# Loading index words in pieces, pacing a row gather and clearing sums bank by bank in a graph layer

## The chip, the cores and the metric

The kernel runs on one core of a Trainium2 chip. The metric is the device time of one execution in microseconds; the time before is the median of three runs. Five engines work side by side: TensorE (PE, matrix products), VectorE (DVE), ScalarE (ACT), GpSimd (POOL) and SyncE (SP), each with its own queue of instructions, and they wait for each other by semaphores.

## The reference

Four residual layers follow each other on x (256 nodes of 512 values): a graph diffusion, a mixture of experts, a tensor product over the edges of a graph, and a second mixture of experts. The change lies in the third. Cut to that:

```python
x1 = layernorm(x)[src].reshape(-1, 16, 32)        # 4352 edges, a row of the source node each
x2 = edge_attr.reshape(-1, 16, 32)
i1, i2, i3 = path_indices[:, 0], path_indices[:, 1], path_indices[:, 2]   # 64 paths
contrib = path_coeffs[None, :, None] * x1[:, i1, :] * x2[:, i2, :]
edge_out = zeros(4352, 16, 32).at[:, i3, :].add(contrib)
x = x + zeros(256, 512).at[dst].add(edge_out.reshape(-1, 512))
```

So for each of 64 paths a segment of 32 values of the gathered row is multiplied with a segment of the edge's own row and a coefficient, and the product is added to a segment of the edge's result; the results are then summed by destination node. Which segments a path takes is known only from the input, so they are read at run time.

## The kernel before, in words

**Tiles and blocks.** The 4352 edges are 34 tiles of 128 edges, one edge to a partition. They are worked in three blocks of 10, 14 and 10 tiles (`BLOCKS`, L38). Within a block the kernel goes through the 64 paths, all tiles of the block at once. Of a block's tiles, the first `KEPT` (6, 6, 4) are summed on PE in PSUM, the others on DVE in SBUF.

**A path's steps.** For an ordinary path ACT first multiplies the edge segment by the coefficient into one of 12 slots (`scale`, L498 to L508); it waits until PE and DVE are done with what the slot held twelve paths ago. DVE multiplies the slot by the gathered row's segment (L843), and adds the part of the tiles that it sums itself (`add`, L845 to L852). PE adds the other tiles' part with a product by the identity (L1135, L1138). For the first `DIRECT` paths of a block (16, 16, 0; L56) ACT is not needed: DVE multiplies row, edge and coefficient in one instruction of three operands (L838).

**Order on DVE.** The loop (L854 to L858) issues the multiply of path p+1 before the add of path p, and an add waits for the add before it. At the end of a block there is no next multiply.

**Index words.** The three segment numbers of the 64 paths are packed six to a word into one row of SBUF, `path_w`. Its first 22 words hold first segment and output segment, the next 11 the edge segment, the last 11 the output segment alone. `load_words` (L209) loads some of these words into registers of an engine with one load instruction; the segment's column is then made from a word by division, remainder and multiplication on the engine's sequencer. DVE loads words 0 to 24 before the first block (L810) and at the start of the second, and words 0 to 21 at the start of the third (L829); ACT loads 11 words from word 22 (L502) and PE 11 from word 33 (L1119) once a block.

**Gathers.** The rows of the first block come from a product on PE. Those of the second and third are gathered from DRAM by POOL, 128 rows of 2 KB at a time (`gather_rows`, L402 to L411): the 14 of the second block in a row as soon as the normalised rows are written, the 10 of the third when the 64 multiplies of the first block are done, since they take its place.

**Block borders.** When the paths of a block are through, PE closes the banks with products by zero (L1146), and ACT copies the sums of six banks (four in the third block) from PSUM to SBUF (`copy_sums`, L510 to L523); in the third block ACT does that for the second block's sums after `LEAD` = 9 scalings. PE then waits for all copies and for DVE's sums (L1124, L1125), clears the banks (L1130), and begins with the new block's paths. Between paths it scatters the finished block's tiles to the destination nodes (`scatter`, L1083 to L1090), 4 products a tile.

**After the third block** its remaining tiles are scattered, the last five as three parts each (L554 to L559, L860 to L868, L1096), and the second mixture of experts follows.

## Time and profile before

| | |
|---|---|
| median of three runs | 305.75 us (305.58 to 305.83) |
| the profiled execution | 306.77 us |
| its span, first to last instruction | 304.5 us |
| mean granted TensorE clock | 0.989 |
| busy PE, DVE, ACT, POOL | 280.7, 223.9, 138.2, 38.9 us |

The profile gives times from the span's start. An engine's busy time counts the instructions that the engine itself executes; what its sequencer does (register loads, register arithmetic, waits) is marked with a q behind the engine's name (DVEq) and is not counted as busy. Matrix products are pipelined, so the time of one in a row is longer than the distance to the next. A weight load is called PEld. Idle time of an engine before an instruction stands in square brackets behind it, with what ended it.

### The profile page before, as it was taken

Reading aid. Unit: us, or ns where it says so; the run is one execution under the profiler, and the core shown is the slowest. Engines: PE = TensorE matmul, PEld = TensorE weight load, DVE = VectorE, ACT = ScalarE, POOL = GpSimd, SP = SyncE. Lnnn points to the kernel's source line nnn. Section 1 sums busy time; section 2 is a strip of 40 time slices with the busy share of each in tenths; the row PEclk is TensorE's granted clock in tenths of the full one; section 3 lists DMA queues with packets and bytes.
Section 4 is the critical chain, followed back from the end, with each engine's and each line's share of the span. In section 5 each row is a group of like instructions: output and inputs, shape, how many; then the busy total and the mean of one; then the engine's idle time right before and its main releaser. Section 6 shows DMA issues by size and latency. Waiting matters only on the chain.

```text
span 304.5 us, 5739 instructions
## 1 busy us (share of the span) xinstructions
PE 280.7 (92%) x1728; PEld 195.1 (64%) x1728; DVE 223.9 (74%) x640; ACT 138.2 (45%) x272; POOL 38.9 (13%) x49
## 2 busy tenths in 40 slices
PE   5898899999999899998899999958999999999995
PEld 3665598886444578886676676734666664578731
DVE  5969648062348899996999999978899968454231
ACT  3200241112125188862187777494888847012220
POOL 3000040000007740003860000000000032000000
PEclk9999999999999999999999999995999999999999
DMA  6899920000014744241540000003445347000001
GB/s 227 298 404 429 446 111 0 0 3 0 19 50 139 205 142 131 79 142 44 165 139 2 0 1 3 0 19 141 137 143 159 118 152 261 0 2 2 2 0 69
DMA packets 12286, 33.38 MB, mean 110 GB/s; under 512 B 3297, under 2 KB 3298, under 8 KB 12002
## 3 DMA queue, kind: packets, MB, share of 16 engines
q1 hardware_dynamic: 10338, 26.73, 24.1%
q0 software_dynamic: 1920, 6.29, 7.2%
q8 instruction: 15, 0.25, 0.4%
q14 instruction: 13, 0.11, 0.1%
HBM read 31.97 MB, written 1.05 MB: 108 GB/s over the span
## 4 chain that ended last, share of the span: by engine, by line
PE 78%; DVE 9%; ACT 4%; issue 4%; DVEq 2%; ACTq 1%; DMA 1%; SPq 0%
PE psum L1089 15%; PE psum L1135 14%; PE psum L1039 9%; PE psum L942 5%; PE psum L1063 5%; PE psum L1068 4%; PE psum L1138 4%; DVE big L852 4%; PE psum L974 2%; PE psum L1192 2%; PE psum L1217 2%; PE psum L1211 2%; PE psum L989 2%; PE psum L1096 2%; ACT prod L506 2%
## 5 line engine op out<-in xcount | busy, mean ns | idle before, releaser
L1089 PE MATMUL psum<-big,dst_oh 128*128 128x512 f32 x116 | 55.5, 608 | 0.0
L506 ACT ACTIVATE prod<-edges,coef_b 128x320 f32 (+1 forms) x65 | 35.7, 587 | 13.6 <-PE psum L1138 10.8
L408 POOL DMA_INDIRECT big<-xn_rows,big x24 | 28.2, 1176 | 85.7 <-DMA xn_rows<-xn 48.0
L843 DVE TENSOR_TENSOR prod<-big,prod 128x320 f32<-128x320 f32 (+1 forms) x65 | 34.0, 523 | 0.0
L1135 PE MATMUL psum<-prod,ident 128*128 128x128 f32 x160 | 31.5, 294 | 0.7 <-issue 0.2
L1089 PEld LDWEIGHTS psum<-big,dst_oh 128*128 128x128 f32 x116 | 20.7, 196 | 16.5 <-issue 16.3
L1135 PEld LDWEIGHTS psum<-prod,ident 128*128 128x128 f32 x160 | 23.9, 190 | 9.5 <-issue 7.7
L1039 PE MATMUL psum<-edges,big 128*128 128x256 f32 x128 | 28.3, 381 | 0.0
L852 DVE TENSOR_TENSOR big<-big,prod 128x128 f32 (+2 forms) x80 | 27.7, 346 | 0.2 <-DVE big L852 0.2
L1039 PEld LDWEIGHTS psum<-edges,big 128*128 128x128 f32 x128 | 24.1, 190 | 3.5 <-DVE edges L776 0.3
L506 ACT ACTIVATE xparts<-edges,coef_b 128x320 f32 (+1 forms) x41 | 22.7, 586 | 5.7 <-PE psum L1138 3.1
L843 DVE TENSOR_TENSOR xparts<-big,xparts 128x320 f32<-128x320 f32 (+1 forms) x41 | 21.3, 521 | 1.7 <-ACT prod L506 1.7
L1135 PE MATMUL psum<-xparts,ident 128*128 128x128 f32 x96 | 19.2, 299 | 1.0 <-issue 0.6
L942 PE MATMUL psum<-iota_b,zero_b 128*128 128x256 bf16 x137 | 18.4, 288 | 0.0
L1138 PE MATMUL psum<-prod,ident 128*128 128x64 f32 x110 | 18.4, 249 | 0.0
L506 ACT ACTIVATE xn<-edges,coef_b 128x320 f32 (+1 forms) x26 | 15.0, 591 | 6.3 <-PE psum L1138 3.8
L506 ACT ACTIVATE src_t<-edges,coef_b 128x320 f32 (+1 forms) x28 | 15.7, 585 | 4.5 <-PE psum L1135 3.7
L1142 PE MATMUL psum<-iota_b,zero_b 128*128 128x256 bf16 x64 | 17.5, 273 | 0.0
L1135 PEld LDWEIGHTS psum<-xparts,ident 128*128 128x128 f32 x96 | 14.5, 196 | 4.4 <-issue 3.9
L852 DVE TENSOR_TENSOR big<-big,xparts 128x192 f32 (+2 forms) x48 | 16.8, 351 | 0.2 <-DVE big L852 0.2
L1138 PEld LDWEIGHTS psum<-prod,ident 128*128 128x128 f32 x110 | 16.7, 192 | 0.0
L942 PEld LDWEIGHTS psum<-iota_b,zero_b 128*128 128x128 bf16 x137 | 14.0, 104 | 3.2 <-issue 0.7
(193 smaller groups left out, 486.7 us busy)
## 6 DMA issues: line engine op xcount, KB each, us to landing
big<-in_w SPq DMA_DIRECT2D x3, 2048.0 KB, 15.8
edges<-in_f SPq DMA_DIRECT2D x11, 512.0 KB, 3.4
edges<-in_edge SPq DMA_DIRECT2D x1, 3584.0 KB, 24.0
edges<-in_edge SPq DMA_DIRECT2D x1, 2560.0 KB, 23.7
edges<-in_edge SPq DMA_DIRECT2D x5, 512.0 KB, 3.5
edges<-in_f SPq DMA_DIRECT2D x1, 2560.0 KB, 10.7
big<-in_gnn_w SPq DMA_DIRECT2D x1, 1024.0 KB, 6.0
xs<-in_x SPq DMA_DIRECT2D x1, 512.0 KB, 3.5
```

The lines of the kernel that those rows point to most:

```text
L408: nc.gpsimd.indirect_dma_start(out=x1g[b % 2][:, i, :], out_offset=None, in_=xn_rows, in_offset=bass.IndirectOffsetOnAxis(ap=idx_i[:, 0, F ...
L506: nc.scalar.activation(slot(n)[:, 0:BLOCKS[b], :], edges[:, FIRST[b]:FIRST[b] + BLOCKS[b], bass.ds(single_column(words[b], p), U)], ACT.Co ...
L843: nc.vector.tensor_tensor(v, xg[:, 0:tiles, bass.ds(first_column(words, p), U)], v, ALU.mult).then_inc(mults, 1)
L852: nc.vector.tensor_tensor(v, v, slot(p0 + p)[:, KEPT[b]:tiles, :], ALU.add).then_inc(sums, 1)
L942: mm(to[:, 0:N], zero_b[:], iota_b[:], start=True, stop=True)
L1039: last = mm(bank[2 + c % 4][:, n * N:(n + 1) * N], w[:, kc, c * P:(c + 1) * P], xnT[:, kc, :], start=kc == 0, stop=kc == KC - 1)
L1063: last = mm(bank[2 + h], hT[:, c, h * P:(h + 1) * P], w2_sb[:, c, :], start=c == 0, stop=c == HC - 1)
L1068: last = mm(gather_bank(t), src_t[:, h, t * P:(t + 1) * P], xparts[:, k, h, :], start=h == 0 and k == 0, stop=h == H - 1 and k == 2)
L1089: last = mm(bank[2 + h], dst_oh[:, n % DR, h * P:(h + 1) * P], tile_sums(b, t), start=n == 0, stop=False)
L1135: last = mm(path_sums(to), ident[:], product[:, 0:PT].rearrange("p t u -> p (t u)"), start=False, stop=False, skip_group_check=True)
L1138: last = mm(pair_sums(to), ident[:], product[:, PT:KEPT[b]].rearrange("p t u -> p (t u)"), start=False, stop=False, skip_group_check=True)
L1142: mm(bank[4][:, 0:N], zero_b[:], iota_b[:], start=False, stop=False, skip_group_check=True)
```

## The change

1. DVE's words for the next block are loaded in pieces by `words_behind`, after certain adds: behind path 52 words 0 to 6, behind path 58 words 7 to 13, behind path 61 the words of the edge segments (only if the next block has paths of three operands: 3 words for the second block, none for the third), and behind path 4 of the new block words 14 to 21.
2. DVE's loop runs over all 192 paths, so that the first multiply of a block is issued before the last add of the block before.
3. In the first block 28 paths instead of 16 take three operands (27 words before the first block instead of 25).
4. Of the second block's 14 gathers eight are issued as before; the other six wait for 2, 6, 10, 14, 18 and 22 multiplies of the first block.
5. In the third block ACT copies the second block's first four banks after 6 scalings instead of 9, and the other two after 11.
6. PE clears each bank when that bank is copied, with two dummy products after each; the waits for DVE's sums and for all copies move to the scatters.

```diff
-    LEAD = 9
+    LEAD, REST_LEAD = 6, 11
...
-    DIRECT = [16, 16, 0]
+    WORD_PIECES = [(52, 0, 7), (58, 7, 7), (61, ROW_PATHS, 0)]
+    LAST_WORDS = (4, 14)
+    DIRECT = [28, 16, 0]
+    FREE_ROWS = 8
...
                 for i in range(BLOCKS[b]):
+                    if b == 1 and i >= FREE_ROWS:
+                        pool.wait_ge(mults, 4 * (i - FREE_ROWS) + 2)
                     nc.gpsimd.indirect_dma_start(
...
-            def copy_sums(b):
+            def copy_sums(b, lo, hi):
...
-                for i, q in enumerate(sum_banks(b)):
+                for i, q in enumerate(sum_banks(b)[lo:hi], lo):
                     act.wait_ge(block_ps, banks_before(b) + i + 1)
...
                 if b == 2 and p == LEAD - 1:
-                    copy_sums(1)
+                    copy_sums(1, 0, PT)
+                if b == 2 and p == REST_LEAD - 1:
+                    copy_sums(1, PT, 8)
...
-                dve.wait_ge(cleared[b], 1 if b < NB - 1 else BLOCKS[b] - KEPT[b])
-
-                if b:
-                    words = load_words(dve, 0, ROW_PATHS + -(-DIRECT[b] // 6))
...
+            words = [words] + [[None] * ROW_PATHS for _ in range(1, NB)]
+
+            def words_behind(n):
+
+                b, p = divmod(n, NP)
+                if b and p == LAST_WORDS[0]:
+                    words[b][LAST_WORDS[1]:ROW_PATHS] = load_words(dve, LAST_WORDS[1], ROW_PATHS - LAST_WORDS[1])
+                if b + 1 < NB:
+                    for at, lo, count in WORD_PIECES:
+                        if p == at and lo < ROW_PATHS:
+                            words[b + 1][lo:lo + count] = load_words(dve, lo, count)
+                        elif p == at and DIRECT[b + 1]:
+                            words[b + 1][lo:] = load_words(dve, lo, -(-DIRECT[b + 1] // 6))
+
+            def multiply(n):
...
+            def add(n):
+                b, p = divmod(n, NP)
+                if p == 0:
+                    dve.wait_ge(mults, n + 1)
+                    dve.wait_ge(cleared[b], 1 if b < NB - 1 else BLOCKS[b] - KEPT[b])
+                if n:
+                    dve.wait_ge(sums, n)
...
-                multiply(0)
-                for p in range(NP):
-                    if p + 1 < NP:
-                        multiply(p + 1)
-                    add(p)
+            multiply(0)
+            for n in range(NP * NB):
+                if n + 1 < NP * NB:
+                    multiply(n + 1)
+                add(n)
+                words_behind(n)
...
             def scatter(b, n, t):
-                if t == FIRST[b]:
+                if n == FIRST[b]:
+                    pe.wait_ge(sums, NP * (b + 1))
+                if t == FIRST[b] or n == 0:
 
                     pe.wait_ge(block_out, banks_before(b + 1))
...
-                if b:
-                    pe.wait_ge(block_out, banks_before(b))
-                    pe.wait_ge(sums, NP * b)
-                else:
+                if b == 0:
...
-                for q in sum_banks(b):
+                for i, q in enumerate(sum_banks(b)):
+                    if b:
+                        pe.wait_ge(block_out, banks_before(b - 1) + i + 1)
                     mm(bank[q], zero_b[:], dst_ohb[:, 0:2, :].rearrange("p t n -> p (t n)"), start=True, stop=False)
+                    for _ in range(2 if b else 0):
+                        mm(bank[4][:, 0:N], zero_b[:], iota_b[:], start=False, stop=False, skip_group_check=True)
```

The bodies of `multiply` and `add` are otherwise those of before, with path numbers counted over all blocks.

## Rows read from the trace of the kernel before

**Rows 1.** Windows: us, busy us (instructions) of PE, PEld, DVE, ACT, POOL, clock, DMA.
```profile
112.00:141.80 29.80, 28.95 (x220) 25.70 (x220) 29.48 (x98) 20.68 (x39) 0.39 (x1) 1.00 0.30 93
...
158.70:201.30 42.60, 39.38 (x255) 30.32 (x254) 42.35 (x98) 29.98 (x56) 0.00 (x0) 1.00 0.02 5
...
208.50:213.50 5.00, 5.00 (x17) 3.06 (x16) 3.82 (x12) 1.28 (x3) 0.00 (x0) 0.60 0.33 121
213.50:249.70 36.20, 36.20 (x175) 23.38 (x175) 34.17 (x101) 28.65 (x65) 1.12 (x3) 1.00 0.40 133
```

**Rows 2.** Timeline of DVE at the first border: start, time, instruction, idle before.
```profile
140.66 0.48 DVE L843 TENSOR_TENSOR prod<-big,prod 128x320 f32<-128x320 f32 x1
...
143.94 0.68 DVE L838 SCALAR_TENSOR_TENSOR prod<-big,coef_b,edges 128x448 f32 x1 [2.10 <-issue]
144.54 0.68 DVE L838 SCALAR_TENSOR_TENSOR xn<-big,coef_b,edges 128x448 f32 x1
```

**Rows 3.** Timeline of DVE at the second border.
```profile
199.79 0.61 DVE L843 TENSOR_TENSOR xparts<-big,xparts 128x448 f32<-128x448 f32 x1
...
203.12 0.89 DVE L843 TENSOR_TENSOR xparts<-big,xparts 128x320 f32<-128x320 f32 x2 [1.74 <-ACT prod L506]
...
204.19 0.48 DVE L843 TENSOR_TENSOR src_t<-big,src_t 128x320 f32<-128x320 f32 x1
```

**Rows 4.** Chain of waits at the first border: start, time, what.
```profile
141.69 1.85 DVEq L213
...
143.59 0.19 DVEq L838
```

**Rows 5.** Timeline of DVE, paths 2, 15 and 16 of the first block.
```profile
101.93 0.55 DVE L838 SCALAR_TENSOR_TENSOR prod<-big,coef_b,edges 128x320 f32 x1
...
111.25 0.55 DVE L838 SCALAR_TENSOR_TENSOR prod<-big,coef_b,edges 128x320 f32 x1
...
111.93 0.49 DVE L843 TENSOR_TENSOR prod<-big,prod 128x320 f32<-128x320 f32 x1
```

**Rows 6.** Chain of waits, address arithmetic of a multiply, first and second block.
```profile
137.37 0.15 DVEq L843
...
197.51 0.16 DVEq L843
```

**Rows 7.** Timeline of DVE, the multiplies that this arithmetic was for.
```profile
137.64 0.48 DVE L843 TENSOR_TENSOR src_t<-big,src_t 128x320 f32<-128x320 f32 x1
...
198.05 0.61 DVE L843 TENSOR_TENSOR xn<-big,xn 128x448 f32<-128x448 f32 x1
```

**Rows 8.** Line 213, register loads: ns shortest/median/longest, first and last start.
```profile
L213 DVEq TENSOR_LOAD <-path_w x3: 1836/1849/2097, 91.5 to 201.1; - x3
L213 PEldq TENSOR_LOAD <-path_w x3: 2642/2651/2822, 97.0 to 201.0; - x3
L213 ACTq TENSOR_LOAD <-path_w x3: 2384/2389/2607, 98.3 to 196.3; - x3
```

**Rows 9.** Timeline of POOL, the last gather of the second block's rows.
```profile
109.33 1.10 POOL L408 DMA_INDIRECT big<-xn_rows,big  x1 [0.30 <-issue]
```

**Rows 10.** Timeline of PE and DVE as the third block starts.
```profile
206.81 1.89 PE L1130 MATMUL psum<-big,zero_b 128*128 128x512 bf16 x4 [4.04 <-ACT big L521]
...
214.01 0.49 DVE L843 TENSOR_TENSOR src_t<-big,src_t 128x320 f32<-128x320 f32 x1 [1.69 <-ACT src_t L506]
```

**Rows 11.** Timeline of PE and DVE in the third block and at its end.
```profile
229.64 1.88 PE L1089 MATMUL psum<-big,dst_oh 128*128 128x512 f32 x4
231.36 0.38 PE L1135 MATMUL psum<-prod,ident 128*128 128x128 f32 x2
231.58 0.61 PE L1135 MATMUL psum<-xn,ident 128*128 128x128 f32 x4
...
247.20 0.48 DVE L843 TENSOR_TENSOR src_t<-big,src_t 128x320 f32<-128x320 f32 x1
...
248.80 1.03 PE L1146 MATMUL psum<-big,zero_b 128*128 128x512 bf16 x4
```

More of the change, by code:

```diff
@@ L814, in _ @@
             dve.wait_ge(gathered_odd, BLOCKS[0] // 2)
-            for b in range(NB):
-                tiles, p0 = BLOCKS[b], NP * b
-                xg, es = x1g[b % 2], rest_sums[b]
-                if b == 0:
-                    dve.wait_ge(gathered, copied_before(tiles))
-                else:
-                    dve.wait_ge(row_in[b], 16 * tiles)
-                if b == 0:
-                    dve.wait_ge(xn_out, 16 * H)
-                if DIRECT[b]:
-                    dve.wait_ge(edge_in[b], 16)
-                dve.wait_ge(cleared[b], 1 if b < NB - 1 else BLOCKS[b] - KEPT[b])
-                if b:
-                    words = load_words(dve, 0, ROW_PATHS + -(-DIRECT[b] // 6))
-                def multiply(p):
-                    v = slot(p0 + p)[:, 0:tiles, :]
-                    if direct(b, p):
-                        if p0 + p >= SLOTS:
-                            dve.wait_ge(psums, p0 + p + 1 - SLOTS)
-                        i2 = single_column(words[ROW_PATHS:], p)
-                        nc.vector.scalar_tensor_tensor(
-                            out=v, in0=xg[:, 0:tiles, bass.ds(first_column(words, p), U)], scalar=coef_b[:, p:p + 1],
-                            in1=edges[:, FIRST[b]:FIRST[b] + tiles, bass.ds(i2, U)], op0=ALU.mult, op1=ALU.mult).then_inc(mults, 1)
-                        return
-                    dve.wait_ge(scaled, sum(not direct(*divmod(n, NP)) for n in range(p0 + p + 1)))
-                    nc.vector.tensor_tensor(v, xg[:, 0:tiles, bass.ds(first_column(words, p), U)], v, ALU.mult).then_inc(mults, 1)
-                def add(p):
-                    if p == 0:
-                        dve.wait_ge(mults, p0 + p + 1)
-                    if p0 + p:
-                        dve.wait_ge(sums, p0 + p)
-                    v = es[:, :, bass.ds(out_column(words, p), U)]
-                    nc.vector.tensor_tensor(v, v, slot(p0 + p)[:, KEPT[b]:tiles, :], ALU.add).then_inc(sums, 1)
-                multiply(0)
-                for p in range(NP):
-                    if p + 1 < NP:
-                        multiply(p + 1)
-                    add(p)
@@ new lines, in multiply @@
+            def multiply(n):
+                b, p = divmod(n, NP)
+                tiles, xg = BLOCKS[b], x1g[b % 2]
+                if p == 0:
+                    if b == 0:
+                        dve.wait_ge(gathered, copied_before(tiles))
+                        dve.wait_ge(xn_out, 16 * H)
+                    else:
+                        dve.wait_ge(row_in[b], 16 * tiles)
+                    if DIRECT[b]:
+                        dve.wait_ge(edge_in[b], 16)
+                v = slot(n)[:, 0:tiles, :]
+                if direct(b, p):
+                    if n >= SLOTS:
+                        dve.wait_ge(psums, n + 1 - SLOTS)
+                    i2 = single_column(words[b][ROW_PATHS:], p)
+                    nc.vector.scalar_tensor_tensor(
+                        out=v, in0=xg[:, 0:tiles, bass.ds(first_column(words[b], p), U)], scalar=coef_b[:, p:p + 1],
+                        in1=edges[:, FIRST[b]:FIRST[b] + tiles, bass.ds(i2, U)], op0=ALU.mult, op1=ALU.mult).then_inc(mults, 1)
+                    return
+                dve.wait_ge(scaled, sum(not direct(*divmod(m, NP)) for m in range(n + 1)))
+                nc.vector.tensor_tensor(v, xg[:, 0:tiles, bass.ds(first_column(words[b], p), U)], v, ALU.mult).then_inc(mults, 1)
@@ new lines, in add @@
+            def add(n):
+                b, p = divmod(n, NP)
+                if p == 0:
+                    dve.wait_ge(mults, n + 1)
+                    dve.wait_ge(cleared[b], 1 if b < NB - 1 else BLOCKS[b] - KEPT[b])
+                if n:
+                    dve.wait_ge(sums, n)
+                v = rest_sums[b][:, :, bass.ds(out_column(words[b], p), U)]
+                nc.vector.tensor_tensor(v, v, slot(n)[:, KEPT[b]:BLOCKS[b], :], ALU.add).then_inc(sums, 1)
+            multiply(0)
```

6 lines of the change are left out of this document (3 added, 3 removed).

## The prediction

> **What bounds the kernel now.** The page, read first, makes TensorE (PE) the busiest engine by far, with VectorE (DVE) next. Such a share is a mean over stages, so the windows by stage came next [rows 1]. In the first and second block of the graph layer (112 to 141.8 and 158.7 to 201.3 us) DVE has work in all but 0.3 us of either window, while PE has gaps; in the third (213.5 to 249.7) PE shows none, and DVE 2 us. So DVE sets the pace of two blocks, and the third is close between the two. The DVE timeline then shows what happens where blocks meet: 3.28 us from the last multiply of the first block to the first of the second (140.66 to 143.94), where its neighbours are 0.60 apart [rows 2], and 3.33 us (199.79 to 203.12) at the next border, where 0.87 is usual [rows 3]. The chain of waits names the thing in the hole: a register load of 1.85 us on DVE's own sequencer [rows 4]. The program lets nothing overlap it: the last add of a block is issued, then the load, then the next multiply.
>
> **The change, part by part.** The sum is made against the profiled run, 306.77 us (span 304.5 and 2.27 around it); the median of the runs is 305.75, so differences are carried over to that.
>
> *Borders.* The multiply that follows a border is now issued ahead of the last add. At the first border the 3.28 becomes 0.60, and the next multiply, 0.60 later today, then has the last add in between and comes 0.80 later: 3.28 - 0.60 - 0.20 = **-2.48 us**. At the second, 3.33 becomes 0.87, and the step behind it grows from about 0.41 (two multiplies in one row, 0.89) to 0.74: **-2.12 us** [rows 2, 3]. The rows gathered for the second block don't hold this back: the last of the paced gathers is let go by 22 multiplies, near 116.5 us (path 2 at 101.93, 20 steps of 0.72 behind it, [rows 5]), some 24 us before it is needed.
>
> *Word loads.* Two loads (25 and 22 words) become seven pieces: 7, 7, 3 and then 8 words around the first border, 7, 7 and 8 around the second. None is free. The sequencer issues one multiply and one add ahead and then waits for the previous add, so a load in between is hidden only by what the next multiply was ready early. The chain shows it: in the second block the multiply's address arithmetic ended at 197.67 and the multiply started at 198.05, 0.38 later, of which about 0.08 is issue: 0.30 us of cover; in the first block it ended at 137.52 for a start at 137.64: 0.04 [rows 6, 7]. I take 0.04 for each of three pieces, 0.30 for each of two, and 0.12, between them, for the two at path 4: together 0.96 us.
>
> The price of a piece has no row. What there is [rows 8]: DVE's 25 words took 1.849 us at the first border (2.097 at 91.5, under other work) and its 22 words 1.836, all from word 0; ScalarE's (ACT) 11 words, from word 22, took 2.38 to 2.39, and PE's 11, from word 33, 2.64 to 2.65. So the time doesn't go by the count of words. Bounds for a piece: by DVE's dearest rate per word, 1.849/25 = 0.074 (0.52 for 7 words), below; the whole 1.85 for a piece of any size, above. Loads that begin inside the row cost 2.39/11 = 0.217 and 2.65/11 = 0.241 a word, and five of the seven pieces begin inside it (words 7, 14 and 22), so I take the mean of those rates, 0.229, for their 33 words: 7.56 us. The two pieces from word 0 begin as DVE's whole load does, but are short: between 0.52 and 7 x 0.229 = 1.60, and I take the middle, 1.06, twice: 2.12. Sum 9.68, less the cover of 0.96: **+8.7 us**.
>
> The Trainium skill, in "Advanced Engine Details and Errata" under Memory Cachelines, says that SBUF is read in lines of 16 bytes, and that an access to another line costs more than one to the same line. If a load paid once for each four words that lie together, the pieces would cost 4.75 us instead of 9.68, and the sum would be a gain; that is a rival below.
>
> *Twelve more paths of three operands, in the first block.* DVE multiplies edge, row and coefficient in one instruction there, instead of taking ACT's scaled product. From path 2 to path 16 fourteen such steps took 101.93 to 111.93, 0.714 each; the forty-seven others up to path 63 took 28.73 us, to 140.66: 0.611 with a few hiccups, 0.60 as a rule [rows 2, 5]. From path 22 on one more division stands in the address arithmetic, so 12 x 0.12 = **+1.4 us**. ACT is spared 12 scalings, which it did in time that it otherwise waits: it works 20.7 of the 29.8 us [rows 1].
>
> *Gathers.* Eight on GpSimd (POOL) are issued as today, and six are spread to about 118 us. Today the last of the fourteen ends at 110.43, and the step of path 15, from 111.25 to 111.93, is 0.68 against a mean of 0.714: little sign that steps shorten without gathers [rows 5, 9]. So the pace buys DVE nothing that I can see, nor costs it: 0, and within 0.03 a step, 0.8 us over 28, either way. POOL's queue behind them holds only the third block's gathers, which wait for 64 multiplies anyhow.
>
> *Third block's start.* Today ACT copies six banks behind nine scalings, PE idles 4.04 us for it, the granted clock from 208.5 to 213.5 is 0.60 on the mean (between the levels of 1.2 and 2.4 GHz, after that idleness), and DVE later waits 1.69 us for ACT [rows 1, 10]. Afterwards four banks are copied after six scalings, and PE clears each as it comes. Of the dummy products, 20 in all, each has half the columns of a clearing one, which took 1.89/4 = 0.47 on the slow clock, so at most 0.24; PE runs them while it waits for ACT's next copy, and without that cover they would cost at most 1.9 us of PE's 5 us of slack in the third block, and 2.9 in the second, where PE has more. That wait on DVE goes: **-1.69 us**. PE then needs 64 pairs of products at 0.22 and 14 scatters at 1.72, 38.2 us, less than DVE's 64 steps of 0.68 (61 took 204.19 to 247.20, less the 1.69), 43, and at the end is no longer behind: today its closing products start at 248.80, although the last multiply ended at 247.68; with PE level they follow by about 0.7 us: **-0.45 us** [rows 3, 10, 11]. What comes after that end (scatter, split sums, experts) is unchanged and shifts with it.
>
> Sum: -2.48 - 2.12 + 8.7 + 1.4 - 1.69 - 0.45 = **+3.4 us**, so 310.1 for a profiled run and **309.1** at the median.
>
> **Rivals.** The sign hangs on one price: all other terms make -5.3 us, so with the cover of 0.96 the seven pieces break even at 6.3 us together, 0.9 each.
>
> 1. *Faster, loads go by words.* 47 words at 0.074 cost 3.5, less cover 2.5: -2.8, so 302.9. For it: 25 words in 1.85. Against: 22 words should then take 1.63 and took 1.836, and 11 took more [rows 8]. Chance 0.15.
>
> 2. *Faster, loads go by lines of four words.* 25 words touch seven lines, 0.264 each; the pieces touch 2, 3, 2 and 3, then 2, 3 and 3, in all 18: 4.75 us, less cover 3.8: -1.6, so 304.2. The mechanism is the same border gain with a cheaper load. For it: 25 words are cheaper each than 11 that start inside a line. Against: 22 words are six lines and should take 0.26 less than 25, but took 0.01 less [rows 8]. Chance 0.13. It is what the Trainium skill's Memory Cachelines ("Advanced Engine Details and Errata") would give; those two rows don't bear it out.
>
> 3. *Slower still, a load costs the same whatever its size.* 7 x 1.84 = 12.9, less cover 11.9: +6.6, so 312.3. For it: 25 and 22 words alike. Against: three engines, three prices. Chance 0.12.
>
> 4. *The load doesn't hold the sequencer.* Then the pieces cost nothing, -5.3: 300.4, until PE's 38 us bind about a microsecond above that. Against: today the address arithmetic starts 0.05 us after the load ends, never in it [rows 4]. Chance 0.04.
>
> **How the numbers follow.** The forecast keeps 0.56. Its own range, with 0.217 to 0.264 (1.849/7, the dearest rate in rival 2) a word and 0.52 to 1.85 for the pieces from word 0, is 307.6 to 311.9. A measurement of this kernel tells about 0.2% (0.6 us) from no change. Faster by more than that: rivals 1, 2 and 4, 0.32. Slower: the forecast and rival 3, less what lies near the break-even, 0.62. Same: 0.06. Both signs hold much, so the range runs from rival 1 to rival 3: 302.6 to 312.3, leaving out rival 4 and the tails.
>
> **What would show it.** In the profile after: seven short register loads on DVE's queue besides the first, each with a hole in DVE's work nearly as long as the load behind it (right), or steps of 0.60 and 0.87 throughout (wrong). Their durations decide between the rivals: 1.6 for 7 words from word 7 and about 1.06 from word 0 for my sum, 0.5 for rival 1, 0.8 for rival 2, 1.8 for rival 3. The borders themselves should show 0.60 and 0.87. PE's granted clock should stay at 1.00 through 200 to 215. Direct steps of 0.72 up to path 27 confirm the +1.4; 0.60 there, or shorter steps while few gathers run, would say that I misread what the pace is for.

## The result and the profile after

The changed kernel took **310.66 us** (median of seven runs, 310.27 to 311.22) beside 306.34 for the kernel before on the same chip (eight runs, 305.58 to 306.72): ratio 1.0145, 95% interval 1.0131 to 1.016. It is slower, by 4.3 us; the forecast was +3.4, and 309.1 from a median of 305.75. The profiled execution took 310.53 us, its span 308.7 (before: 306.77 and 304.5), its mean granted clock 0.988.

Windows of the changed kernel, with the columns of [rows 1]; the stages have moved, so the borders of the windows have too:

```profile
112.00:146.50 34.50, 30.46 (x218) 26.21 (x217) 30.95 (x97) 19.98 (x36) 1.89 (x2) 0.97 0.33 100
162.50:207.00 44.50, 39.70 (x250) 30.20 (x248) 42.49 (x97) 31.70 (x59) 0.00 (x0) 0.99 0.01 4
204.00:208.00 4.00, 2.97 (x15) 2.76 (x16) 4.00 (x10) 3.89 (x9) 0.00 (x0) 0.73 0.00 0
208.00:212.00 4.00, 4.00 (x23) 2.31 (x22) 3.58 (x11) 2.73 (x6) 0.00 (x0) 0.85 0.40 114
212.00:252.50 40.50, 39.72 (x184) 25.31 (x182) 39.17 (x116) 32.04 (x73) 0.00 (x0) 1.00 0.39 136
```

DVE, which had work in all but 0.3 us of the first block's window before [rows 1], now stands idle for 3.5 of 34.5 us there (30.95 busy), and for 2 of 44.5 in the second block. The third block, where it was idle 2 us, is down to 1.3, nearly all of it the hole of the last load. So time has gone into holes on the engine that sets the pace.

The holes have names. These are the seven added register loads of DVE, one after the other, from the groups of the loads' line (shortest, median and longest ns, then the start in us):

```profile
L216 DVEq TENSOR_LOAD <-path_w x1: 1052/1052/1052, 136.8 to 136.8; - x1
L216 DVEq TENSOR_LOAD <-path_w x1: 1634/1634/1634, 141.5 to 141.5; - x1
L216 DVEq TENSOR_LOAD <-path_w x1: 754/754/754, 144.9 to 144.9; - x1
L216 DVEq TENSOR_LOAD <-path_w x1: 1840/1840/1840, 151.6 to 151.6; - x1
L216 DVEq TENSOR_LOAD <-path_w x1: 1044/1044/1044, 196.0 to 196.0; - x1
L216 DVEq TENSOR_LOAD <-path_w x1: 1625/1625/1625, 202.0 to 202.0; - x1
L216 DVEq TENSOR_LOAD <-path_w x1: 1843/1843/1843, 211.2 to 211.2; - x1
```

In order they are: 7 words from word 0, 7 from word 7, 3 from word 22, 8 from word 14, then 7, 7 and 8 again. Together 9.79 us. (25 words in one load took 1.85 [rows 8].) What each does to DVE shows in its timeline around the first border (start, time, instruction, idle before):

```profile
138.15 0.49 DVE L857 TENSOR_TENSOR xn<-big,xn 128x320 f32<-128x320 f32 x1 [0.94 <-ACT prod L511]
...
141.18 0.48 DVE L857 TENSOR_TENSOR src_t<-big,src_t 128x320 f32<-128x320 f32 x1
...
143.37 0.49 DVE L857 TENSOR_TENSOR prod<-big,prod 128x320 f32<-128x320 f32 x1 [1.51 <-issue]
...
144.59 0.48 DVE L857 TENSOR_TENSOR prod<-big,prod 128x320 f32<-128x320 f32 x1
...
145.91 0.49 DVE L857 TENSOR_TENSOR prod<-big,prod 128x320 f32<-128x320 f32 x1 [0.63 <-issue]
...
146.62 0.71 DVE L852 SCALAR_TENSOR_TENSOR prod<-big,coef_b,edges 128x448 f32 x1
...
147.45 0.67 DVE L852 SCALAR_TENSOR_TENSOR xn<-big,coef_b,edges 128x448 f32 x1
...
153.78 0.68 DVE L852 SCALAR_TENSOR_TENSOR src_t<-big,coef_b,edges 128x448 f32 x1 [1.60 <-PE psum L1157]
```

The load at 141.49, behind path 58's add, ends at 143.12, and the multiply that had to wait for it starts at 143.37; between two multiplies lie 2.19 us (141.18 to 143.37) instead of 0.60. The idle time in brackets is 1.51 for a load of 1.63. Releasers such as "ACT prod" and "PE psum" in these rows are the semaphore that came last by the profile, done long before; the sequencer was in its load. The border itself has closed: path 63's multiply at 145.91 and the second block's first at 146.62 are 0.71 apart, against 3.28 [rows 2].

The second border and the start of the third block, same view:

```profile
206.47 0.61 DVE L857 TENSOR_TENSOR xparts<-big,xparts 128x448 f32<-128x448 f32 x1
...
207.34 0.48 DVE L857 TENSOR_TENSOR xparts<-big,xparts 128x320 f32<-128x320 f32 x1
...
208.08 0.48 DVE L857 TENSOR_TENSOR xparts<-big,xparts 128x320 f32<-128x320 f32 x1
...
213.26 0.49 DVE L857 TENSOR_TENSOR prod<-big,prod 128x320 f32<-128x320 f32 x1 [1.68 <-ACT xn L511]
```

0.87 instead of 3.33, then 0.74. The bracket of 1.68 is the load of 8 words that began at 211.2, not a wait for ACT. The wait of 1.69 us that DVE had at 214.01 [rows 10] is gone.

The direct paths, DVE's timeline at paths 15, 18, 27 and 28 of the first block:

```profile
111.31 0.55 DVE L852 SCALAR_TENSOR_TENSOR prod<-big,coef_b,edges 128x320 f32 x1
...
113.50 0.60 DVE L852 SCALAR_TENSOR_TENSOR xn<-big,coef_b,edges 128x320 f32 x1
114.59 0.55 DVE L852 SCALAR_TENSOR_TENSOR xparts<-big,coef_b,edges 128x320 f32 x1
...
120.47 0.55 DVE L852 SCALAR_TENSOR_TENSOR prod<-big,coef_b,edges 128x320 f32 x1
...
121.14 0.48 DVE L857 TENSOR_TENSOR prod<-big,prod 128x320 f32<-128x320 f32 x1
```

From path 15 to path 28 it takes 9.83 us (111.31 to 121.14). Before, the same 13 steps took 8.14 (from 111.25 [rows 5] to 119.39), and one of them was stretched, to 0.81 (113.74 to 114.55); here one is stretched to 1.09 (113.50 to 114.59). The other steps are 0.67 to 0.79, 0.73 as a rule. The kernel before:

```profile
113.74 0.48 DVE L843 TENSOR_TENSOR xparts<-big,xparts 128x320 f32<-128x320 f32 x1
...
114.55 0.48 DVE L843 TENSOR_TENSOR xparts<-big,xparts 128x320 f32<-128x320 f32 x1
...
119.39 0.48 DVE L843 TENSOR_TENSOR prod<-big,prod 128x320 f32<-128x320 f32 x1
```

Last, PE in the third block, and the end of the layer on DVE and PE:

```profile
208.60 1.77 PE L1165 MATMUL psum<-big,zero_b 128*128 128x512 bf16 x6
210.30 0.38 PE L1147 MATMUL psum<-big,zero_b 128*128 128x512 bf16 x1
...
251.76 0.48 DVE L857 TENSOR_TENSOR src_t<-big,src_t 128x320 f32<-128x320 f32 x1
...
252.95 1.03 PE L1165 MATMUL psum<-big,zero_b 128*128 128x512 bf16 x4
```

DVE's last multiply is 4.56 us later than before (247.20), PE's closing products 4.15 later (248.80) [rows 11]; the span is 4.2 longer. All of the loss has come by then, and nothing behind it changes.

### The profile page after: what moved, and what is told of

It is laid out like the page before. It is cut to its first block, busy times and chain, and to the rows that moved or that the text cites. A ratio compares the mean times of both kernels' runs of the same rounds, so it can differ in the third digit from the quotient of the medians.

```text
span 308.7 us, 5761 instructions
## 1 busy us (share of the span) xinstructions
PE 285.1 (92%) x1748; PEld 198.8 (64%) x1748; DVE 226.3 (73%) x640; ACT 131.5 (43%) x260; POOL 36.9 (12%) x49
## 3 DMA queue, kind: packets, MB, share of 16 engines
HBM read 31.97 MB, written 1.05 MB: 107 GB/s over the span
## 4 chain that ended last, share of the span: by engine, by line
PE 72%; DVE 12%; issue 5%; DVEq 4%; ACT 4%; DMA 1%; ACTq 0%; SPq 0%
PE psum L1107 12%; PE psum L1154 12%; PE psum L1055 9%; DVE big L867 5%; PE psum L958 5%; PE psum L1079 4%; PE psum L1084 4%; PE psum L1157 3%; PE psum L990 2%; PE psum L1211 2%; PE psum L1236 2%; PE psum L1230 2%; PE psum L1005 2%; DVEq L857 2%; PE psum L1114 2%
## 5 line engine op out<-in xcount | busy, mean ns | idle before, releaser
L1107 PE MATMUL psum<-big,dst_oh 128*128 128x512 f32 x116 | 53.9, 593 | 0.0
L511 ACT ACTIVATE prod<-edges,coef_b 128x320 f32 (+1 forms) x60 | 33.1, 591 | 21.8 <-PE psum L1157 19.5
L413 POOL DMA_INDIRECT big<-xn_rows,big x24 | 26.2, 1092 | 91.1 <-DMA xn_rows<-xn 48.0
L1154 PE MATMUL psum<-prod,ident 128*128 128x128 f32 x160 | 32.8, 302 | 3.6 <-DVE prod L857 2.6
L857 DVE TENSOR_TENSOR prod<-big,prod 128x320 f32<-128x320 f32 (+1 forms) x60 | 31.6, 527 | 5.3 <-issue 3.6
L1154 PEld LDWEIGHTS psum<-prod,ident 128*128 128x128 f32 x160 | 24.7, 195 | 12.9 <-issue 11.4
L511 ACT ACTIVATE xparts<-edges,coef_b 128x320 f32 (+1 forms) x38 | 21.0, 589 | 4.6 <-DVE big L867 2.5
L857 DVE TENSOR_TENSOR xparts<-big,xparts 128x320 f32<-128x320 f32 (+1 forms) x38 | 19.9, 524 | 0.0
L1157 PEld LDWEIGHTS psum<-prod,ident 128*128 128x128 f32 x110 | 17.6, 201 | 0.0
L1154 PE MATMUL psum<-src_t,ident 128*128 128x128 f32 x64 | 13.6, 302 | 2.8 <-DVE src_t L857 2.2
L511 ACT ACTIVATE xn<-edges,coef_b 128x320 f32 (+1 forms) x24 | 13.8, 594 | 5.5 <-PE psum L1157 4.6
```

Of the source, the lines that this page charges most:

```text
L413: nc.gpsimd.indirect_dma_start(out=x1g[b % 2][:, i, :], out_offset=None, in_=xn_rows, in_offset=bass.IndirectOffsetOnAxis(ap=idx_i[:, 0, F ...
L511: nc.scalar.activation(slot(n)[:, 0:BLOCKS[b], :], edges[:, FIRST[b]:FIRST[b] + BLOCKS[b], bass.ds(single_column(words[b], p), U)], ACT.Co ...
L857: nc.vector.tensor_tensor(v, xg[:, 0:tiles, bass.ds(first_column(words[b], p), U)], v, ALU.mult).then_inc(mults, 1)
L1107: last = mm(bank[2 + h], dst_oh[:, n % DR, h * P:(h + 1) * P], tile_sums(b, t), start=n == 0, stop=False)
L1154: last = mm(path_sums(to), ident[:], product[:, 0:PT].rearrange("p t u -> p (t u)"), start=False, stop=False, skip_group_check=True)
L1157: last = mm(pair_sums(to), ident[:], product[:, PT:KEPT[b]].rearrange("p t u -> p (t u)"), start=False, stop=False, skip_group_check=True)
```

## The experiments

The theory of the prediction: the loss is what the pieces cost on DVE's sequencer, and that because a load that begins inside the row pays for each word; the closed borders give back half of it, and direct paths and the third block's start about cancel. Against it stood three others: where a load begins doesn't matter for its price; the direct paths and the paced gathers carry the loss; or PE, its clock and ACT do, which have to wait through DVE's holes. (PE's clock is answered by the result already: an execution of the changed kernel at a mean granted clock of 0.998 took 310.38 us, still 4.0 more than the kernel before.) The expectations give their theories letters: A is the prediction's reading, or the one that the traces so far had left, and the others are its rivals. In every run the kernel before ran beside it on the same chip.

**1. The price of a load by itself.** Fifteen loads of different counts and first words were put into the kernel before, ahead of the first block, into registers that nothing reads.

```diff
             words = load_words(dve, 0, ROW_PATHS + -(-DIRECT[0] // 6))
+            for lo, count in ((0, 1), (0, 2), (0, 3), (0, 4), (0, 8), ...):
+                load_words(dve, lo, count)
```

> The kernel before with 15 more register loads on DVE's queue behind the first one, into registers that nothing reads: (first word, count) = (0,1) (0,2) (0,3) (0,4) (0,8) (0,16) (0,22) (4,4) (8,8) (2,4) (7,7) (14,8) (20,5) (24,4) (24,11). Only their durations matter; the whole gets some 10 us longer. Theory A (a load that starts at a multiple of four words fetches four at a time and the rest one by one, any other start goes one by one, each fetch 0.23 to 0.27 us): 1 word 0.3; 4 at 0, at 4 and at 24 0.3; 8 at 0 and at 8 0.55; 16 at 0 1.1; 22 at 0 1.84; 4 at 2 0.95; 7 at 7 1.63; 8 at 14 1.84; 5 at 20 0.5; 11 at 24 1.25. Theory B (cheap only from word 0, else 0.23 a word): 4 at 4 0.93, 8 at 8 1.84, 4 at 24 0.93, 11 at 24 2.55. Theory C (a price for each line of four words touched): 4 at 2 0.55, 7 at 7 0.8, 8 at 14 0.8, 22 at 0 1.6.

306.51 beside 306.52. DVE's queue shows the usual three loads alone (2.11, 1.85 and 1.83 us): the other fifteen are not in the profile of the program that ran, probably because nothing reads their registers. It says nothing of the price.

**2. Loads that start at a multiple of four words.** The edge segments' words move from word 22 to word 24, the others behind them, and the pieces start at words 0, 8, 24 and 16 (8, 8, 3 and 6 words), the second behind path 59 instead of 58. DVE's first load, ahead of the first block, becomes two (22 and 5 words). All else is as in the changed kernel.

```diff
...
-    WORD_PIECES = [(52, 0, 7), (58, 7, 7), (61, ROW_PATHS, 0)]
-    LAST_WORDS = (4, 14)
+    COL_AT = -(-ROW_PATHS // 4) * 4
+    WORD_PIECES = [(52, 0, 8), (59, 8, 8), (61, ROW_PATHS, 0)]
+    LAST_WORDS = (4, 16)
...
-                    words[b] = load_words(act, ROW_PATHS, COL_PATHS)
+                    words[b] = load_words(act, COL_AT, COL_PATHS)
...
-                            words[b + 1][lo:] = load_words(dve, lo, -(-DIRECT[b + 1] // 6))
+                            words[b + 1][lo:] = load_words(dve, COL_AT, -(-DIRECT[b + 1] // 6))
...
```

> The changed kernel with the words of the edge segments moved to begin at word 24, and the pieces cut at multiples of four: 8 words from 0, 8 from 8, 3 from 24, 6 from 16. Theory A: pieces of 0.55, 0.55, 0.75 and 0.8 instead of 1.05, 1.63, 0.75 and 1.84; seven pieces take 4.6 us instead of 9.8, and the kernel is 5.1 us faster than the changed one, about 0.8 us faster than the kernel before (ratio 0.997). Theory B: 1.84 for the second and 1.4 for the last piece, nothing gained in sum: 310.5 (ratio 1.014). Theory D (the time was lost to the twelve paths of three operands and the pacing, not to the loads): also 1.014.

305.70 us (12 runs) beside 306.52: ratio 0.9976, interval 0.9967 to 0.9986. That is five microseconds less than the changed kernel. By the trace the seven loads take 4.79 us instead of 9.79, though they load as many words, in pieces of about the same size. Of its loads, 8 words from word 8 behind path 59 of the first block, 6 from word 16 at path 4 of the second, 8 from word 8 behind path 59 of the second, and ACT's three of 11 words:

```profile
L217 DVEq TENSOR_LOAD <-path_w x1: 595/595/595, 142.4 to 142.4; - x1
L217 DVEq TENSOR_LOAD <-path_w x1: 829/829/829, 150.8 to 150.8; - x1
L217 DVEq TENSOR_LOAD <-path_w x1: 595/595/595, 200.3 to 200.3; - x1
...
L217 ACTq TENSOR_LOAD <-path_w x3: 1197/1206/1407, 98.9 to 199.2; - x3
```

8 words from word 8 take 0.60 us, where 7 from word 7 took 1.63; ACT's same 11 words take 1.20 from word 24, where they took 2.39 from word 22 [rows 8]. PE's 11, now from word 35, are as dear as from word 33 (2.65). The price hangs on the first word, and with it most of the loss: theory A of the expectation holds, B and D fall. (B is the prediction's own rule, that a load which begins inside the row pays for each word: word 8 lies inside it too.)

**3. Whole loads at the border.** The pieces and the loop over all paths are undone; the rest of the change stays.

```diff
...
+                if p == NP - 1 and b + 1 < NB:
+                    words[b + 1] = load_words(dve, 0, ROW_PATHS + -(-DIRECT[b + 1] // 6))
...
-                if n + 1 < NP * NB:
+                if n % NP == 0 and n:
+                    multiply(n)
+                if n % NP + 1 < NP:
                     multiply(n + 1)
```

> The changed kernel with the words loaded whole at the border as before (25 and 22 words between the last add and the next multiply, which is no longer issued ahead); the rest of the change stays. If the pieces cost 9.8 us less a cover of about 1, and the borders gave back 4.6, this is 4.2 us faster than the changed kernel: equal to the kernel before within 0.7 us (ratio 0.998 to 1.002). Theory D: no more than 1 us faster than the changed kernel (1.011 or more).

306.26 us (12 runs) beside 306.52: ratio 1.000, 0.9988 to 1.0013. The pieces with their loop cost 310.66 - 306.26 = 4.4 us; by the trace it is 8.85 of holes less 4.47 at the borders, 4.4.

**4. Sixteen direct paths, no pace.** Parts 3 and 4 of the change undone.

```diff
-    DIRECT = [28, 16, 0]
+    DIRECT = [16, 16, 0]
...
-                    if b == 1 and i >= FREE_ROWS:
-                        pool.wait_ge(mults, 4 * (i - FREE_ROWS) + 2)
```

> The changed kernel with 16 paths of three operands in the first block instead of 28 and all 14 gathers issued at once, as before; the pieces stay. Theory A: the DVE steps of paths 16 to 27 go back from 0.72 to 0.60, 1.4 to 1.7 us faster than the changed kernel (ratio 1.009). Theory D: it falls back to the kernel before, ratio 1.000 or less.

308.83 us (6 runs): ratio 1.009, 1.007 to 1.011, 1.8 less than the changed kernel. That is the 1.69 that the thirteen steps above show.

**5. The kernel before with 28 direct paths and the paced gathers**, nothing else.

```diff
-    DIRECT = [16, 16, 0]
+    DIRECT = [28, 16, 0]
...
+                    if b == 1 and i >= 8:
+                        pool.wait_ge(mults, 4 * (i - 8) + 2)
```

> The kernel before with 28 paths of three operands in the first block and the paced gathers alone. Theory A: twelve DVE steps of 0.72 instead of 0.60, and nothing from the pacing: 1.4 to 1.7 us slower than before (ratio 1.005). The distance from here to the kernel with whole loads at the border (ratio 1.000) is then what the new start of the third block is worth: 1.5 to 2.1 us. Rival (the pacing spares DVE something): within 0.6 us of the kernel before.

306.97 us (12 runs) beside 306.45: ratio 1.0025, 1.0011 to 1.004, half of what was expected. The third block's start, PE and DVE in their timelines:

```profile
208.49 1.33 PE L1132 MATMUL psum<-big,zero_b 128*128 128x512 bf16 x4 [4.04 <-ACT big L523]
...
214.58 0.49 DVE L845 TENSOR_TENSOR src_t<-big,src_t 128x320 f32<-128x320 f32 x1 [0.34 <-ACT src_t L508]
```

PE idles 4.04 us as before [rows 10] and begins to clear 1.68 us later, as DVE does, but DVE waits only 0.34 us there instead of 1.69. Most of the difference goes with PE's granted clock: before it was 0.50 from 206 to 212 us; here it is 1.00 until 208, 0.77 from 208 to 210 and 0.50 only from 210 to 212. PE clears its banks in 1.33 us instead of 1.89, and its first scatter takes 2.90 instead of 3.45. So DVE comes to this place 1.92 us later, and the product that it needs from ACT is there 0.57 us later (214.58 for 214.01): 1.35 of the direct paths' 1.9 us were taken out of a wait that stood in the kernel before anyway. The two terms are not independent. This is one trace; what lets the clock fall later here was not tried.

**6 and 7. Pace and direct paths apart.** Run 6 takes only the wait in the gathers' loop out of the changed kernel (28 direct paths, all gathers at once); run 7 only sets the direct paths back to 16 (paced gathers, the last of which come beside paths of two operands).

```diff
-                    if b == 1 and i >= FREE_ROWS:
-                        pool.wait_ge(mults, 4 * (i - FREE_ROWS) + 2)
```

> The changed kernel with all 14 gathers issued at once, 28 paths of three operands kept. Theory A: the pacing is worth nothing: the same as the changed kernel within 0.5 us (ratio 1.013 to 1.016). Rival (the pacing helps DVE beside the paths of three operands): slower than 1.017.

310.43 us (4 runs), ratio 1.014, 1.0122 to 1.0159: the pace is worth nothing.

```diff
-    DIRECT = [28, 16, 0]
+    DIRECT = [16, 16, 0]
```

> The changed kernel with the paced gathers but 16 paths of three operands, so that two gathers run beside DVE's two-operand products. Theory A: as with 16 paths and no pacing, 1.009 of the kernel before. Rival (two-operand products and gathers hinder each other): slower than that by the length of a gather or two, 1 to 2 us (1.012 to 1.016).

309.25 us (5 runs), ratio 1.0096, 1.0081 to 1.011, not told apart from run 4. The two gathers that came beside steps of two operands took 1.36 and 1.17 us, and the steps kept their 0.60, but for one of 0.92 (runs 8 and 9 have one of 0.93 or 0.94 at the same path, without a gather). In the first block, then, neither engine is much in the other's way.

**8. A version made from this.** Sixteen direct paths, no pace; the first 16 words of the second block are loaded ahead of the first block, where DVE waits anyway, the others behind paths 58 and 60, and the third block's words by fours behind paths 48, 50 to 58. Every load starts at a multiple of four.

```diff
-    WORD_PIECES = [(52, 0, 7), (58, 7, 7), (61, ROW_PATHS, 0)]
-    LAST_WORDS = (4, 14)
-    DIRECT = [28, 16, 0]
+    AHEAD = 16
+    LOADS = [[(58, 16, 4), (60, 20, 5)], [(48 + 2 * k, 4 * k, 4 - 2 * (k == 5)) for k in range(6)], []]
+    DIRECT = [16, 16, 0]
...
+            next_words = load_words(dve, 0, AHEAD)
```

> The changed kernel with 16 paths of three operands, no pacing, 16 of the second block's 25 words loaded ahead of the first block where DVE waits for PE anyhow, the other nine from words 16 and 20 behind paths 58 and 60, and the third block's words by fours, behind every second path from 48 to 58 of the second block. Theory A: loads of 0.3 and 0.55 us at the first border, less 0.08 of cover, and at the second border six of 0.3 to 0.5 with 0.3 of cover each; against the kernel before -2.5 -2.1 -1.7 -0.4 +0.8 +0.3 = -5.6 us: 300.7 (ratio 0.982). If loads in the loop stall DVE by more than their length less the cover, or PE binds the third block, 302 to 304 (0.986 to 0.993).

**301.82 us** (4 runs, 301.49 to 302.45) beside 306.45: ratio 0.986, 0.9841 to 0.9879. It beats both kernels, by 4.6 us and, across the two comparisons, by some 8.8. Its loads of the first and second block, and DVE's multiplies around a load of four words in the second:

```profile
L216 DVEq TENSOR_LOAD <-path_w x2: 343/468/593, 138.8 to 140.4; - x2
L216 DVEq TENSOR_LOAD <-path_w x6: 342/346/536, 186.7 to 195.8; - x6
```

```profile
186.42 0.62 DVE L852 TENSOR_TENSOR xn<-big,xn 128x448 f32<-128x448 f32 x1
...
187.35 0.63 DVE L852 TENSOR_TENSOR xn<-big,xn 128x448 f32<-128x448 f32 x1
...
188.22 0.62 DVE L852 TENSOR_TENSOR xparts<-big,xparts 128x448 f32<-128x448 f32 x1
```

A load of 0.34 us in the second block makes its step 0.93 instead of 0.87: the cover of 0.30 that the prediction read off the chain [rows 6, 7] hides it almost whole. The gain is 1.0 us less than expected. In the trace that is spread: the two loads of the first block cost 0.88 instead of 0.77, the six of the second 0.57 instead of 0.3, the first step behind the first border is 0.79 instead of 0.60, and three steps that no load explains are longer than in the kernel before (0.94 for 0.81 and 0.88 for 0.72 in the first block, 0.91 for 0.67 in the third).

**9. The third block's start alone.** The changed kernel with whole loads at the border, 16 direct paths and no pace (the edits of runs 3 and 4 together): what is left is parts 5 and 6.

> The changed kernel with three parts undone: whole word loads at the borders with nothing issued ahead of them, 16 direct paths, all gathers at once. What is left of the change is the third block's new start (copies after 6 and 11 scalings, banks cleared one by one, later waits). By the prediction's terms this is worth the wait of 1.69 us on DVE and 0.45 us at the end: 2.1 us, ratio 0.993. The rival, after the run with the old start and 28 direct paths: the wait of 1.69 shrinks only as far as DVE is later, but without direct paths DVE is not later, so the full gain shows here (0.993) and the direct paths cost their full 1.4 us with the new start (this kernel against the one with whole loads, 28 direct paths and the new start: 1.4 us apart). If instead the new start is worth only 0.7 us, as the difference between the two runs with 28 direct paths has it, the ratio is 0.998 and the direct paths cost nothing here either.

305.09 us (6 runs) beside 306.53: ratio 0.995, 0.9935 to 0.9965, so 1.4 us instead of 2.1, between the two figures expected. DVE's timeline at the place of the 1.69 us:

```profile
212.84 0.36 DVE L859 TENSOR_TENSOR big<-big,xparts 128x192 f32 x1 [0.23 <-issue]
```

The wait for ACT is gone; what is left is 0.23 of idle time that is put down to issue, in a step of 0.99 instead of 0.67. PE's mean clock from 208.5 to 213.5 is 1.00, 0.60 before [rows 1]. From the first multiply that stands alone (102.32 here, 101.93 before) to PE's closing products the trace is 1.85 us shorter than that of the kernel before, near the 2.1; the first multiply itself comes 0.4 later, ahead of all that the edit touches. Against run 3, which adds the 28 direct paths and the pace, it is 1.2 us faster: with the wait gone, the direct paths cost nearly all of what their steps show.

**10. One load in the loop.** The changed kernel with a single load of 25 (22) words behind path 61 in place of the pieces.

```diff
...
-                    for at, lo, count in WORD_PIECES:
-                        if p == at and lo < ROW_PATHS:
...
+                if p == 61 and b + 1 < NB:
+                    words[b + 1] = load_words(dve, 0, ROW_PATHS + -(-DIRECT[b + 1] // 6))
```

> The changed kernel with one load of 25 (22) words behind path 61 in place of the pieces; the multiply of the new block is issued ahead of the last add. If a load costs what the traces show and is hidden only by the cover, DVE waits 1.85 - 0.04 and 1.84 - 0.30 us at the two loads, 3.35 in all, instead of 8.85 for the pieces: 5.5 us faster than the changed kernel, ratio to before about 0.997 (whole loads at the border itself: 1.000; the loads' place in the loop saves only the cover and the work that the border holds up besides them). If a load in the loop is hidden more than that, 0.985.

306.45 us (12 runs), ratio 0.9999, 0.9987 to 1.0012: no gain over run 3. At the second border something new stands, on POOL and DVE:

```profile
159.50 42.48 POOL L413 DMA_INDIRECT big<-xn_rows,big  x1 [0.30 <-issue]
```

```profile
202.62 0.63 DVE L851 TENSOR_TENSOR xparts<-big,xparts 128x448 f32<-128x448 f32 x1 [1.45 <-ACT src_t L511]
...
204.42 0.49 DVE L851 TENSOR_TENSOR xparts<-big,xparts 128x320 f32<-128x320 f32 x1 [0.84 <-DMA big<-xn_rows,big]
```

The last of the ten gathers for the third block, elsewhere 0.94 to 1.56 us, lasts 42.48: from the end of the second block's direct paths to the hole that the load makes in DVE's work (201.2 to 202.6). DVE then waits for its rows, and the border is 1.80 instead of 0.87. In this execution, the one with a profile, that takes the 0.9 us that were expected as gain.

**11 and 12. Where that gather stands.** Run 10 with 8, and with 20, direct paths in the second block instead of 16.

```diff
-    DIRECT = [28, 16, 0]
+    DIRECT = [28, 8, 0]
```

> The run with one load behind path 61, with 8 instead of 16 direct paths in the second block. In that run the last gather of the third block's rows was issued at 159.5 us, as the second block's direct paths ended at about 160, and lasted 42.5 us, until DVE's hole at the load (201.2 to 202.6); DVE's first multiply of the third block waited 0.84 us for it. Theory P: a gather that comes up beside two-operand steps without gaps (tiles of 448 and 256) does not get through; with 8 direct paths these begin near 153, so that some five gathers stand until a hole at about 199, and go through then, 0.95 us each, which DVE has to wait for at the border: 3 to 4 us there, less 0.9 for the shorter border of that run and up to 1 for 8 paths of two operands, ratio to before 1.005 to 1.012. Theory Q: the late gather has another cause (its own descriptors, the queue), and two-operand steps let gathers through, as they did in the first block in the run with 16 paced direct paths (1.36 and 1.17 us): all ten gathers take 0.9 to 1.6 us, the border is 0.87, ratio 0.994 to 0.997.

```profile
150.60 1.56 POOL L413 DMA_INDIRECT big<-xn_rows,big  x1 [0.31 <-issue]
152.47 48.52 POOL L413 DMA_INDIRECT big<-xn_rows,big  x1 [0.30 <-issue]
201.29 0.95 POOL L413 DMA_INDIRECT big<-xn_rows,big  x1 [0.31 <-issue]
...
205.04 0.94 POOL L413 DMA_INDIRECT big<-xn_rows,big  x1 [0.30 <-issue]
```

```profile
208.81 0.49 DVE L851 TENSOR_TENSOR xparts<-big,xparts 128x320 f32<-128x320 f32 x1 [6.22 <-DMA big<-xn_rows,big]
```

Five gathers stand or queue now, the first for 48.52 us, and DVE waits 6.22 us at the border: in this execution it goes as theory P has it. The wait is longer than the 3 to 4 expected: the last gather ends on POOL at 205.98, and DVE goes on at 208.81. The profiled execution took 310.48 us; two others took 310.9 and one 305.2. That one has no profile; it seems that the gathers don't stand in every execution, and no ratio is given.

```diff
-    DIRECT = [28, 16, 0]
+    DIRECT = [28, 20, 0]
```

> The same run with 20 direct paths in the second block instead of 16, so that all ten gathers fall beside direct paths. Theory P: the last gather takes 0.9 to 1.6 us, the second border is 0.87 instead of 1.80, 0.9 us gained less up to 0.3 for four steps of 0.93 instead of 0.87: ratio 0.997 to 0.998, against 1.000 for that run. Theory Q: the late gather stays or its cost shows elsewhere, ratio 1.000 to 1.001.

```profile
159.49 1.55 POOL L413 DMA_INDIRECT big<-xn_rows,big  x1 [0.30 <-issue]
```

```profile
202.84 0.62 DVE L851 TENSOR_TENSOR xparts<-big,xparts 128x448 f32<-128x448 f32 x1 [1.45 <-ACT src_t L511]
203.71 0.48 DVE L851 TENSOR_TENSOR xparts<-big,xparts 128x320 f32<-128x320 f32 x1
```

The same gather, issued at the same time, takes 1.55 us, and the border is 0.87. That part is as theory P has it, in one profile for each of the three kernels. The time is 306.26 us (6 runs), ratio 0.9999, with an interval of 0.997 to 1.0028: too wide to tell the expected 0.9 us from none.

## Why the prediction was right

The sign and the size were right, and the mechanism too, as far as this kernel's pieces go: the register loads hold DVE's sequencer and cost nearly their whole length. The stated range says little, since it held both signs (302.6 to 312.3, with a chance of 0.62 for slower); what counts are the steps. Here they are, measured in the trace of the changed kernel, in us:

| step | forecast | measured | from |
|---|---|---|---|
| seven loads | 9.68 | 9.79 | the durations above |
| their cover | -0.96 | -0.94 | holes of 1.02, 1.58, 0.72, 1.67, 0.75, 1.34, 1.77: 8.85 |
| first border | -2.48 | -2.34 | 0.71 for 3.28, then 0.83 for 0.60 |
| second border | -2.12 | -2.13 | 0.87 for 3.33, then 0.74 for 0.41 |
| 12 direct paths | +1.4 | +1.69 | 9.83 for 8.14 |
| third block's wait | -1.69 | -1.77 | gone |
| end | -0.45 | -0.41 | 1.19 from multiply to closing products, 1.60 before |
| sum | +3.4 | +3.9 | span +4.2, median +4.3 |

- *The price of a piece*, on which the sign hung, was taken from rows of other engines: 1.06 and 1.60 us for 7 words, 0.69 for 3, 1.83 for 8, against 1.05, 1.63, 0.75 and 1.84. The step that worked was to ask where a load begins, not only how many words it has. But the rule that was drawn from it, dear from any word inside the row, is wrong: 8 words from word 8 took 0.60 in run 2. It held here because words 7, 14 and 22 are no multiples of four. And the 1.06 for the pieces from word 0 was the middle of two bounds, with no reason behind it; that it met 1.05 is luck.
- *The cover* was right in sum, not in its parts: 0.29 and 0.28 in the second block (0.30 said), 0.03 to 0.05 in the first (0.04), but 0.17 and 0.07 at path 4 (0.12 each).
- *The direct paths* are the term that was mis-sized, by 0.3: the twelve steps cost 1.41 more than ordinary ones, as said, but the one stretched step that lies in this stretch is 1.09 long where it was 0.81 before. Such a step stands in both kernels (0.2 and 0.4 more than its neighbours); another one near path 47, 0.27 too long where the kernel before has one of 0.12, is part of what is left between this sum and the span. What makes such steps was not tried.
- *Terms taken as independent.* The wait at the third block's start was set to go in full, and the direct paths to cost in full. In the whole change that held. For the direct paths alone it doesn't (run 5: 0.5 instead of 1.4): there PE's clock falls later, and the wait for ACT shrinks by 1.35. Run 9 gained 1.4 instead of 2.1, but its wait went in full; its trace lost 0.4 ahead of the paths and 0.3 in a stretched step.
- *PE's clock* was said to stay at 1.00 from 200 to 215 us. It was 0.73 from 204 to 208 and 0.85 from 208 to 212, after PE had waited with DVE through the loads behind paths 52 and 58 (2.98 us of work from 196 to 200, 3.50 from 200 to 204, and 1.18 idle in one piece up to 204.69). DVE shows no wait for it there. In run 2, with shorter loads, and in run 9, without pieces, it is 1.00 through these stretches.
- *The gathers* cost nothing, as said, in this kernel. The reason given was weak: that steps are no longer beside gathers says nothing of gathers beside another kind of step. Runs 10 to 12 show that a gather can stand 40 us and more; here the second block's direct paths end late enough.

Of the rivals, the first (a price by words) fell on 1.05 and 1.63 us for 7 words, where it has 0.52; the third (one price for all) on 0.75 for 3 words; the fourth on holes nearly as long as the loads. The second (by lines of four words) fell for these pieces (0.8 forecast for 7 from word 7, 1.63 measured), and yet it was not wholly wrong: with run 2 the durations fit one reading, that a load that begins at a multiple of four takes each full four words in one go and the words left over one by one, and any other load takes all its words one by one, a go being some 0.25 us. 25 words are then six goes and one, 22 five and two, both seven: 1.849 and 1.836, which the prediction held against this rival. The changed kernel's own first load bears that out: 27 words, six goes and three, took 2.55 us where the 25 took 2.10 [rows 8], although both touch seven lines. The reading was made after the fact; run 2's pieces were forecast by it and came within 0.06 us. The 16-byte lines that the Trainium skill names ("Advanced Engine Details and Errata", Memory Cachelines) agree with the full fours of such a start (0.343 us for 4 words), if the row begins with a line; that words lying in one line cost each a go if the load begins elsewhere (7 in 1.63) is not what its rule would give.

## What to carry to other kernels

A register load is not hidden by the engine's queue here unless enough is issued ahead of it: read the cover from the chain of waits (end of the address arithmetic to the start of the instruction that it was for), and cut the loads to what fits into it. Let register loads begin at a multiple of four words, in fours: of the kernels with 16 direct paths, no pace and the new start of the third block, the one with whole loads took 0.995 of the kernel before (run 9), pieces at words 7, 14 and 22 made it 1.009 (run 4), and pieces at multiples of four, with sixteen words moved to where the engine waits anyway, 0.986 (run 8). Run 2 shows the place where a load begins by itself, 5.0 us; what moving the sixteen words is worth by itself was not tried. And before a stage's steps are shortened or moved, look which DMA issues of POOL stand beside them.

## What the runs showed of the hardware that was not expected

- A load's price hangs on its first word: 11 words on ACT 2.39 us from word 22, 1.20 from word 24; on DVE 7 words from word 7 take 1.63, 8 from word 8 take 0.60.
- The same idle time of 4.04 us on PE was followed by a granted clock of 0.50 from 206 to 212 us in the kernel before, and in run 5, where it came 1.7 us later, by 0.77 from 208 to 210 and 0.50 from 210 to 212; both had 0.87 from 212 to 214. The clearing products and the first scatter behind it took 1.1 us less together.
- A gather on POOL that comes up beside the second block's steps of two operands (tiles of 448 and 256 values, no gap on DVE) stood for 42.48 and 48.52 us, until DVE had a hole; beside direct steps of the same tiles it took 0.94 to 1.56, beside two-operand steps of the first block (320 and 128 values) 1.17 and 1.36. DVE's rows show no gap in the other two kinds of step either. The Trainium skill ("SBUF — State Buffer", Who interferes with whom) says that an operation of two tensors in SBUF is in the way only of GpSimd's reads, and infers that it doesn't hold up the writing of a DMA's descriptors. Whether these two rows speak against the inference or agree with the rule on reads is open: the gather also reads its row numbers from SBUF (`big` among its inputs). The rule on reads alone doesn't sort the cases, since the narrow and the direct steps have two operands in SBUF as well; what sets the wide steps apart is open too.
